# A fused attention and expert block: reordered stages, and the first attention's causal mask set on GpSimd

### Which function is being tuned?

```python
def _L0_attn_ref(x, Wq, Wk, Wv, Wo, Wf, bf, Wg, qnw, knw, onw, kconv_w, vconv_w):
    q = group_rmsnorm(x @ Wq, qnw, H)
    k = group_rmsnorm(short_conv(x @ Wk, kconv_w), knw, H)
    v = short_conv(x @ Wv, vconv_w)
    cum = jnp.cumsum(jax.nn.log_sigmoid(x @ Wf + bf), axis=1)
    scores = einsum('bhtd,bhsd->bhts', qh, kh) * scale + (cum_t - cum_s)
    attn = softmax(where(causal, scores, -inf))
    out = einsum('bhts,bhsd->bhtd', attn, vh)
    return (out / rms(out) * onw * silu(x @ Wg)) @ Wo
def _L0_ffn_ref(x, ...):
    h = _rms(x, n1_w)
    x = x + causal_attention(_rms(q), _rms(k), v) @ wo.T      # 16 heads of 8
    xf = _rms(x, n2_w)
    wts = top2(softmax(xf @ gate_w.T))
    return x + sum(wts[e] * expert_e(xf))                     # expert 2 has four layers, expert 3 three
x = x + _layernorm(_L0_attn_ref(_layernorm(x), ...))
x = x + _layernorm(_L0_ffn_ref(_layernorm(x), ...))
```

### Which lines change?

The causal mask of the first attention is no longer added to its scores by TensorE. GpSimd sets the masked places of the exponentials to zero, two selects for each pair of heads, in the new stage `cut`, and `values_a` waits for that stage in place of the exponentials. Beside it, stages move: on VectorE the statistics of the next input, the low half of the gated expert and the logarithm of the gates; on TensorE, ScalarE and VectorE the units of A, the layers e2b and e2c and the pads; on TensorE the running sum of the gates goes behind the turning of y. Two of the four copies of the second attention's queries go from ScalarE to VectorE.

```diff
@@ GpSimd @@
+            def cut(*pairs):
+                def stage(seg):
+                    for p in pairs:
+                        slot, n = score_ring.place(seg, f"A{p}")
+                        pool.wait_ge(scores_read[slot], n + 1)
+                        ahead = probs[slot][:].rearrange("p i (b t) -> p i b t", b=3)
+                        for b in (0, 2):
+                            ins = pool.affine_select(out=ahead[:, :, b, :], in_=ahead[:, :, b, :], compare_op=ALU.is_ge,
+                                                     fill=0.0, base=0, pattern=[[0, 2], [1, P]], channel_multiplier=-1)
+                        ins.then_inc(causal.sem, 1)
+                return "A", stage
...
-                ("E", rstd_f), ("B", square_x2), ("A", lambda s: square_o(s, 0)),
-                ("A", lambda s: square_o(s, 1)), ("B", route), ("A", lambda s: square_o(s, 2)), ("A", norm_o))
+                cut(0, 1), ("E", rstd_f), cut(2), ("B", square_x2), cut(3, 4), ("A", lambda s: square_o(s, 0)), cut(5, 6),
+                ("A", lambda s: square_o(s, 1)), ("B", route), cut(7), ("A", lambda s: square_o(s, 2)), ("A", norm_o))
@@ ScalarE @@
-                for r in range(4):
+                for r in range(2):
                     rows = slice(r * SLOT, (r + 1) * SLOT)
-                    last = act.activation(qTb[rows, 1:4, r, :], qturned[rows, 1:4], ACT.Copy)
...
+                    act.activation(qTb[rows, 1:4, r, :], qturned[rows, 1:4], ACT.Copy).then_inc(q_spread.sem, 1)
...
-                project_q("q10"), gelu_of("e0", h0), project_q("q11"), gelu_of("e2b", h2b), gelu_of("e3b", h3b),
-                ("B", copy_first_k), ("B", copy_first_q), gelu_of("e2c", h2c), ("B", fetch_exp),
-                attend_b(0, 1), ("B", copy_other_pads), attend_b(2), turn("kT", k_turned, 0), attend_b(3), turn("qT", q_turned, 0), attend_b(4),
...
+                tanh_kg_of("k11"), project_q("q10"), gelu_of("e0", h0), project_q("q11"), gelu_of("e3b", h3b),
+                gelu_of("e2c", h2c), ("B", copy_first_k), ("B", copy_first_q), ("B", fetch_exp),
+                attend_b(0, 1), ("B", copy_other_pads), turn("kT", k_turned, 0), attend_b(2), turn("qT", q_turned, 0),
@@ VectorE @@
+            def copy_other_q(seg):
+                bank, slot = filled(seg, "qpT")
+                qturned = bank[:].bitcast(F16).rearrange("p (j t) -> p j t", j=4)
+                for r, done in ((2, q_spread_dve.sem), (3, work_freed[slot])):
+                    rows = slice(r * SLOT, (r + 1) * SLOT)
+                    dve.wait_ge(q_spread.sem, seg.of(q_spread, 4 if r == 2 else 6))
+                    dve.tensor_copy(qTb[rows, 1:4, r, :], qturned[rows, 1:4]).then_inc(done, 1)
...
-            run(dve, silu_kg("k00"), ("B", stats_of_o), ("B", layernorm_o), ("B", stats_of_b), silu_kg("k01"),
-                ("B", layernorm_b), gelu_lo("e2a", h2a), ("B", split_hT), silu_kg("k10"),
...
+            run(dve, silu_kg("k00"), ("E", swiglu_lo), ("B", stats_of_o), ("B", layernorm_o), ("B", stats_of_b),
+                ("B", layernorm_b), silu_kg("k01"), ("B", split_hT), silu_kg("k10"), gelu_lo("e2a", h2a),
...
-                ("A", lambda s: scale_qk(s, 0)), turn("kT", k_turned, 0), ("A", lambda s: scale_qk(s, 1)),
-                turn("qT", q_turned, 0), ("B", first_norm),
-                gelu_lo("e3b", h3b), turn("kT", k_turned, 1), turn("qT", q_turned, 1), ("X", stats_x),
-                gelu_lo("e2c", h2c), turn("kT", k_turned, 2), turn("qT", q_turned, 2),
+                ("A", lambda s: scale_qk(s, 0)), ("B", copy_other_q), ("X", stats_x), turn("kT", k_turned, 0),
+                ("A", lambda s: scale_qk(s, 1)), turn("qT", q_turned, 0), ("B", first_norm), gelu_lo("e3b", h3b),
+                turn("kT", k_turned, 1), gelu_lo("e2c", h2c), turn("qT", q_turned, 1),
+                turn("kT", k_turned, 2), turn("qT", q_turned, 2),
...
-                silu_v(1), ("X", gates_log), ("A", gate_o), silu_v(2), silu_v(3), ("B", swiglu_lo), ("X", take_cum),
+                silu_v(1), ("A", gate_o), silu_v(2), ("X", gates_log), silu_v(3), ("X", take_cum),
@@ TensorE @@
-                        pe.matmul(dst, k2[rows[i], i, p, keys], q2[rows[i], i, p, toks], start=False, stop=False)
-                        last = pe.matmul(score_banks[slot][:, i, cols.start:cols.start + P], identb[:], mask[:],
-                                         start=False, stop=True)
+                        last = pe.matmul(dst, k2[rows[i], i, p, keys], q2[rows[i], i, p, toks], start=False, stop=True)
...
-                pe.wait_ge(scores_read[slot], n + 1)
+                pe.wait_ge(causal.sem, seg.of(causal, p + 1))
...
-                deeper("e2b", l2, "e2a", h2a), deeper("e3b", e3u, "e3a", h3a), ("B", turn_pads),
-                deeper("e2c", l3, "e2b", h2b),
-                attend_b(0, 1, 2), k_unit(0), attend_b(3), q_unit(0), attend_b(4), k_unit(1), attend_b(5), q_unit(1),
+                deeper("e2b", l2, "e2a", h2a), taps_of("k11", 1, 4), project_a("q10"), on_x("e0", up0),
+                project_a("q11"), deeper("e3b", e3u, "e3a", h3a), deeper("e2c", l3, "e2b", h2b), ("B", turn_pads),
+                attend_b(0, 1), k_unit(0), attend_b(2), q_unit(0), attend_b(3), k_unit(1), attend_b(4), q_unit(1), attend_b(5),
...
-                project_v(3), ("X", cumulate), ("A", turn_y))
+                project_v(3), ("A", turn_y), ("X", cumulate))
```

More of the change, by code:

```diff
@@ L51 @@
 SPARE = [("A", "q00"), ("B", "attn_out"), ("E", "e2a"), ("B", "hT"), ("A", "q01"), ("B", "qkv0"), ("B", "qkv1"),
-         ("E", "e3a"), ("A", "q10"), ("E", "e0"), ("A", "q11"), ("E", "e2b"), ("X", "v10"), ("X", "v11")]
+         ("E", "e3a"), ("E", "e2b"), ("A", "q10"), ("E", "e0"), ("A", "q11"), ("X", "v10"), ("X", "v11")]
 ATTENTION = [("B", f"B{p}") for p in range(PAIRS)] + [("A", f"A{p}") for p in range(PAIRS)]
@@ L290, in build @@
         o_copied = signal("o_copied", "A", PAIRS)
+        causal = signal("causal", "A", PAIRS)
         o_squared = signal("o_squared", "A", 3)
@@ L320, in build @@
         q_hi, q_lo = signal("q_hi", "B", 2), signal("q_lo", "B", 1)
-        q_spread = signal("q_spread", "B", 7)
+        q_spread = signal("q_spread", "B", 6)
+        q_spread_dve = signal("q_spread_dve", "B", 1)
         k_spread = signal("k_spread", "B", 1)
@@ L536, in build @@
         V_UNITS = ["v00", "v01", "v10", "v11"]
-        LO_PARTS = ("e2a", "e3a", "e0", "e2b", "e3b", "e2c")
+        LO_PARTS = ("e2a", "e3a", "e2b", "e0", "e3b", "e2c")
         @block.gpsimd
@@ L842, in copy_other_pads @@
                 qturned, qslot = turned_pads(seg, "qpT")
-                for r in range(4):
+                for r in range(2):
                     rows = slice(r * SLOT, (r + 1) * SLOT)
-                    last = act.activation(qTb[rows, 1:4, r, :], qturned[rows, 1:4], ACT.Copy)
-                    if r < 3:
-                        last.then_inc(q_spread.sem, 1)
-                last.then_inc(work_freed[qslot], 1)
+                    act.activation(qTb[rows, 1:4, r, :], qturned[rows, 1:4], ACT.Copy).then_inc(q_spread.sem, 1)
             def copy_aT(seg):
@@ L860, in route @@
                 act.activation(ex[:], ls[:], ACT.Exp).then_inc(route_exp.sem, 1)
-            gelus = ("e2a", "e3a", "e0", "e2b", "e3b", "e2c")
+            gelus = ("e2a", "e3a", "e2b", "e0", "e3b", "e2c")
             def gelu(seg, name, dst):
@@ L905, in _ @@
             run(act, project_q("q00"), tanh_kg_of("k00"), tanh_kg_of("k01"), gelu_of("e2a", h2a), ("B", copy_hT),
-                tanh_kg_of("k10"), project_q("q01"), copy_qkv(0), copy_qkv(1), gelu_of("e3a", h3a), tanh_kg_of("k11"),
-                project_q("q10"), gelu_of("e0", h0), project_q("q11"), gelu_of("e2b", h2b), gelu_of("e3b", h3b),
-                ("B", copy_first_k), ("B", copy_first_q), gelu_of("e2c", h2c), ("B", fetch_exp),
-                attend_b(0, 1), ("B", copy_other_pads), attend_b(2), turn("kT", k_turned, 0), attend_b(3), turn("qT", q_turned, 0), attend_b(4),
-                turn("kT", k_turned, 1), attend_b(5), ("B", lambda s: copy_outT_b(s, 0)), turn("qT", q_turned, 1),
+                tanh_kg_of("k10"), project_q("q01"), copy_qkv(0), copy_qkv(1), gelu_of("e3a", h3a), gelu_of("e2b", h2b),
+                tanh_kg_of("k11"), project_q("q10"), gelu_of("e0", h0), project_q("q11"), gelu_of("e3b", h3b),
+                gelu_of("e2c", h2c), ("B", copy_first_k), ("B", copy_first_q), ("B", fetch_exp),
+                attend_b(0, 1), ("B", copy_other_pads), turn("kT", k_turned, 0), attend_b(2), turn("qT", q_turned, 0),
+                attend_b(3), turn("kT", k_turned, 1), attend_b(4), turn("qT", q_turned, 1), attend_b(5),
+                ("B", lambda s: copy_outT_b(s, 0)),
                 turn("kT", k_turned, 2), attend_b(6), turn("qT", q_turned, 2), turn("kT", k_turned, 3), attend_b(7),
@@ L1333, in swiglu_lo @@
             def swiglu_lo(seg):
-                dve.wait_ge(*used(seg, "e1b"))
-                dve.wait_ge(h1_hi.sem, seg.of(h1_hi, 1))
```

(30 more changed lines are left out.)

### What did one profiled run look like?

How to read it: one execution, slowest core, us unless ns; L and a number is a source line. 1 busy time by engine, 2 the same in 40 slices (tenths; PEclk the granted TensorE clock), 3 DMA queues, 4 the chain that set the end, 5 groups by cost and what they waited for, 6 DMA issues and landing times. The chain is left out here.

```text
span 3315.7 us, 58722 instructions
## 1 busy us (share of the span) xinstructions
PE 2703.2 (82%) x21376; PEld 1814.5 (55%) x21376; DVE 2280.5 (69%) x6114; ACT 1633.7 (49%) x2944; POOL 1073.7 (32%) x1536
## 2 busy tenths in 40 slices
PE   0788888888888888888888888888888888888875
PEld 0455565555565555556565556555556555555653
DVE  5467767667776677776777766767767766777663
ACT  0245445555544555544555544555544555554443
POOL 2232333333233333233333323333323333323320
PEclk9799999999999999999999999999999999999987
DMA  3110111111011111011111101111101111101110
GB/s 109 43 43 16 34 45 41 45 45 38 14 43 45 41 45 43 14 37 45 41 45 45 32 18 45 42 44 45 37 14 44 45 41 45 43 23 28 43 41 4
DMA packets 125109, 128.35 MB, mean 39 GB/s; under 512 B 30484, under 2 KB 111768, under 8 KB 124568
## 3 DMA queue, kind: packets, MB, share of 16 engines
q1 hardware_dynamic: 100248, 74.22, 8.5%
q0 software_dynamic: 24576, 50.38, 6.0%
HBM read 18.85 MB, written 4.98 MB: 7 GB/s over the span
## 5 line engine op out<-in xcount | busy, mean ns | idle before, releaser
L773 ACT ACTIVATE probs<-scores 128x768 f32<-128x768 f32 x256 | 207.4, 810 | 326.7 <-PE scores L1523 326.7
L1521 PE MATMUL scores<-arena 128*128 128x256 f16 (+1 forms) x1024 | 249.2, 254 | 79.0 <-DMA arena<-o_sb 79.0
L1447 PE MATMUL work<-w_k,xh 128*128 128x512 f16 x1024 | 304.7, 379 | 0.0
L1639 PE MATMUL pv<-probs,vb 128*32 128x256 f32 (+1 forms) x2048 | 257.4, 380 | 46.9 <-ACT probs L776 46.8
L604 POOL TENSOR_TENSOR o_sb<-arena 128x512 f32<-128x512 f32 x128 | 132.9, 1038 | 484.4 <-DVE arena L1079 484.4
L733 ACT ACTIVATE tanh_a<-work 128x512 f32<-128x512 f32 x256 | 152.8, 597 | 267.7 <-PE work L1447 264.5
L592 POOL TENSOR_TENSOR t_a<-mv_a,eps_ln 128x2 f32<-128x2 f32 x32 | 16.6, 517 | 727.2 <-DVE mv_a L980 727.2
L1522 PE MATMUL scores<-q,k 70*128 70x256 f16 (+3 forms) x1024 | 238.2, 255 | 0.0
L1498 PE MATMUL work<-ident,arena 128*128 128x128 f32 x1024 | 180.9, 305 | 52.2 <-DVE arena L1129 39.1
L1079 DVE SCALAR_TENSOR_TENSOR arena<-tanh_a,work 128x512 f32<-128x512 f32 x256 | 172.7, 684 | 66.8 <-ACT tanh_a L733 64.8
L776 ACT ACTIVATE probs<-scores 128x768 f32<-128x768 f32 x256 | 203.9, 809 | 13.5 <-PE scores L1620 12.6
(11 more groups left out here) (331 smaller groups left out, 7646.5 us busy)
## 6 DMA issues: line engine op xcount, KB each, us to landing
arena<-arena SPq DMA_DIRECT2D x512, 64.0 KB, 2.0
arena<-o_sb POOLq DMA_DIRECT2D x512, 64.0 KB, 2.3
k<-arena SPq DMA_DIRECT2D x256, 64.0 KB, 2.1
q<-o_sb POOLq DMA_DIRECT2D x256, 64.0 KB, 2.3
x_load<-in_L_attn_x SPq DMA_DIRECT2D x32, 128.0 KB, 2.1
x_keep<-in_L_attn_x SPq DMA_DIRECT2D x32, 128.0 KB, 2.1
out<-x_keep SPq DMA_DIRECT2D x32, 128.0 KB, 1.8
arena<-in_L_attn_kconv_w SPq DMA_DIRECT2D x1, 2048.0 KB
```

The source lines that it names most:

```text
L773: act.activation(probs[slot][:], src, ACT.Exp).then_inc(scores_read[slot], 1)
L1447: last = pe.matmul(out_ap, lhs(a, j), rhs(b, j), start=start and n == 0, stop=stop and n == total - 1)
L1521: pe.matmul(dst, k1[:, i, p, keys], q1[:, i, p, toks], start=True, stop=False)
L1639: last = pe.matmul(dst, vb[:, s, head, :], flat[:, s * 2 * T + i * width:s * 2 * T + (i + 1) * width], start=s == 0, stop=s == 1)
```

### How fast was the old version?

| What | Value |
|---|---|
| Median of 3 runs | 3315.12 us (3311.33 to 3322.44) |
| Profiled execution, its own time | 3317.48 us |
| Its span in the profile | 3315.7 us |
| TensorE busy | 2703.2 us (82%), 21376 products |
| VectorE busy | 2280.5 us (69%) |
| ScalarE busy | 1633.7 us (49%) |
| GpSimd busy | 1073.7 us (32%) |
| Granted TensorE clock, mean | 0.94 |

### Faster or slower?

Run time went up by 8.1%.

The kernel became slower: a median of 3586.56 us (3571.19 to 3597.22, 4 runs) against 3316.4 us for the kernel before, a ratio of 1.081 with a 95% interval of 1.0765 to 1.0856. That is 270 us, or 8.4 us for each of the 32 blocks.

What follows compares the result with a forecast made beforehand. TensorE was taken to set most of a period repeated about 32 times. Gains of at most 6.9 us against 8.5 us lost to selects made each block 1.6 us slower, 51 us in all: 3366 us, range 3260 to 3430.

Steps and rivals of the forecast that it cites:

- The earlier statistics: GpSimd's queue before the turned queries' transfers: statistics early let them go out as units are turned, gaining 2.5 us a block.
- The gains of the new order: Moved stages: 2.5 us for the transfers, 1.6 us at the second attention's scores, 1 us for units a pair sooner.
- The 1.6 us booked at the second attention's scores: TensorE's 53.2 us wait before the second attention's scores: its removal was booked as 1.6 us a block gained.
- the second norm's root for pair 3: GpSimd in the first attention: selects of pairs 3 and 4 stand behind this root, 3.4 us of new waiting.
- the first square for pair 5: GpSimd in the first attention: selects of pairs 5 and 6 stand behind this square, about 2.5 us more waiting.
- All waits for selects: First attention: TensorE's new waiting for GpSimd's selects, 8.5 us a block lost and not given back.
- pairs 0, 2 and 7 together: First attention: waiting for the selects of these pairs, estimated at 2.6 us together.
- 6.9 us of gain: Per block, at most: 2.5 us transfers, 1.6 us second attention's scores, 1 us units sooner, 1.8 us mask products.
- the mask's own products: TensorE, first attention: 32 mask products a block, each moving its successor 0.05 to 0.06 us; removal gains 1.8 us.
- The way to a faster end: First attention starts sooner, selects cost 3.5 us, 3.4 us a block gained: 3206 us; faster by over 0.3% had chance 0.28.

### Why was the prediction wrong?

**The main cause.** TensorE multiplies a pair with its values only when GpSimd has masked it, and the selects stood in GpSimd's list behind steps that end late: the issue of the last transfers, two roots, a square. TensorE waited 278.7 us for them, and its granted clock in the first attention fell from 1.00 to 0.73 in the period read (0.94 to 0.872 over the whole span). With the selects writing elsewhere and TensorE not waiting for them, which leaves the first attention without its mask, the kernel took 3113.17 us, where it takes 3586.56 us with the waits. With the selects waited for but moved ahead of those steps, it took 3140.69 us.

**What held, and what of it was luck.** The earlier statistics do let the turned queries' transfers go out sooner: TensorE's wait of 79.0 us for them is gone. The gains of the new order were booked at 5.1 us a block; the new order alone, with the mask on TensorE, measured 3125.33 us, a gain of 193 us or 6.0 us a block. That the two are near is partly luck. The 1.6 us booked at the second attention's scores came to 0.7 us, as the two waits there fell from 91.5 to 67.6 us in all. And 54.3 us of the gain, 1.7 us a block, are shorter busy time of TensorE for the same 21376 products (2703.2 to 2648.9 us, granted clock 0.940 to 0.953), which the prediction did not book.

The places where the selects would be late were named rightly too, behind the second norm's root for pair 3 and the first square for pair 5. All waits for selects were booked at 8.5 us a block; 278.7 us over 32 blocks are 8.7 us. Here again errors cancel: in the mean of the last 31 blocks pair 3 waited 3.1 us (booked 3.4), pair 5 waited 1.3 us (booked 2.5), and pairs 0, 2 and 7 together 4.4 us (booked 2.6).

**What failed: the sum counted a wait as lost time and nothing more.** It set 8.5 us of waiting against 6.9 us of gain and got 1.6 us a block, 3366 us. The waits also took TensorE to its lower clock, and much of the work between and behind them ran slower. The sum had no term for that. Between the kernel after the change and the same kernel with the selects written aside, TensorE's busy time for the same 20352 products differs by 268.9 us, 8.4 us a block, at a granted clock of 0.872 against 0.944. By the medians of these two (3586.56 and 3113.17 us) the full price of the selects is 473 us or 14.8 us a block, against 8.5 us in the sum; the kernel with the selects aside is 6.4 us a block faster than the kernel before, against the 6.9 us that the sum booked as gain. The difference of 14.8 and 6.4 is the measured loss of 8.4 us a block.

The granted clock has two levels in these traces, and the products show them: gate projections of 512 columns start 0.22 us apart at 2.4 GHz and 0.43 us apart at 1.2 GHz. The Trainium skill's page "TensorE: Matmul & The Clock Gate", section "What's actually happening", lists these two states of the array's clock gate and says that its setting takes only these two values; the trace agrees (0.22 and 0.43 us). The kernel before showed such a fall as well, in the stretch of its second attention, which ran at a mean of 0.87 with TensorE waiting several times; the prediction had that trace at hand and gave the fall no price.

**A smaller miss: the mask's own products.** They were booked at 1.8 us a block, 58 us, from the 0.05 to 0.06 us by which each moves its successor. Without them the kernel is no faster than the noise lets tell: 3113.17 us with the selects aside (ratio 0.9334 to 0.9424) and 3140.69 us with the selects placed early (0.9438 to 0.951), against 3125.33 us with the products on TensorE (0.9392 to 0.9452). TensorE's busy time does fall by 28 us (2648.9 to 2621.0 us, the last two of these), but its waits for VectorE grow: at the gate projections from 15.3 to 33.5 us, at the turning of the second attention's output from 16.6 to 23.6 us, at the routing from 16.1 to 23.7 us, 32.8 us in all. So VectorE seems to take the place on the critical path that the products left; no run tests this by itself.

**The way to a faster end** that the prediction named, the first attention starting so much sooner that GpSimd's other work moves ahead and the selects cost only 3.5 us a block, did not come about. The first attention did start 6 us sooner after the second attention's first scores, but the steps ahead of the selects wait for results of the first attention's own stretch, and so they moved with it.

### What carries over to other kernels?

Work that is given to a lightly used engine takes its place in that engine's list, and what stands ahead of it there decides the cost: the selects took 0.76 us a pair, but those of one pair waited 7 us in line (its exponentials ended at 1748.9 us, its selects began at 1756.3). Before such a move, go through the list of the receiving engine step by step and note for each when its last input arrives; put what the busiest engine waits for ahead of everything that can be late. And where TensorE is the bound, price a wait of 2 us by what the granted clock does around it, not by its length alone: here 278.7 us of such waits came with 268.9 us of longer busy time.

### What did the runs show of the hardware?

- A wait of much the same length can leave the clock or take it down. In the kernel before, TensorE stood 2.08 us just before its first attention, and the whole stretch after it shows a granted clock of 1.00. With the selects moved ahead of the roots and squares, it stood 2.19 us a little later in the same stage, at the values of pair 0, and its products ran at half pace for about 7 us. The fall can also come late: in the changed kernel, after a wait of 1.62 us, the products kept the full pace for some 2 us and then halved it. What tells these cases apart was not tested.
- A select over 128 x 256 numbers took 0.407 us on GpSimd, in place on the exponentials, and 0.408 to 0.412 us from a constant tile into another; VectorE's busy time was 2331.1 us in the new order without them and 2320.1 to 2344.4 us in the four runs of that order with them, so any slowing of VectorE by the selects was under 0.6%.
